# Value products of an attention block made in one unit or in two: a 512-token, 16-head layer on one Trainium2 core

## Chip, core and metric

The kernel runs on one core of one Trainium2 chip. The metric is device time in microseconds (us) of one execution; less is better. All names with an L are lines of the kernel before.

## What is computed

`x` (4 batches of 512 tokens of 256 features) is rotated in fours of features, then goes through a transformer layer with adaptive normalisation. Cut to what matters here:

```
x = _L0_cond_ref(x, theta, phi)                       # a rotation of each four features
emb = silu(_sin_emb(timestep)) @ W_ada + b_ada; scale, shift = split(emb)
x = _ln(x) * (1 + scale) + shift
q, k, v = x @ Wq + bq, x @ Wk + bk, x @ Wv + bv       # 16 heads of 16
scores = einsum('bhqd,bhkd->bhqk', q / 4, k) + attention_bias     # bias: 4 x 16 x 512 x 512 floats
probs = softmax(where(src_mask, -inf, scores))
ctx = einsum('bhqk,bhkd->bhqd', probs, v)
x = x + (ctx @ Wo + bo)
h = _ln(x) * g2 + beta2
out = x + (gelu2(h @ W1 + b1) @ W2 + b2)
```

## The kernel before, in words

Attention is cut into **units**. A unit is one head and 128 query rows against all 512 keys; a batch has 64 of them, counted by `u`, and eight in a row make a **block** (four heads, 256 query rows; `unit`, L307). There are 8 blocks in a batch and 32 in all. A unit passes through the engines so:

- TensorE makes the scores (`qk`, L908) into one of three score banks. It waits until the unit three back has been summed. For the last two units of a block it also adds the mask (L919); for the other six GpSimd adds the mask to the bias in SBUF, two units at a time (`mask_bias`, L530, its operation is L538).
- VectorE adds the bias and finds the row minimum (`sum_max`, L1249, its instructions are L1252).
- ScalarE takes the exponential (`exp`, L715, L717).
- TensorE turns the unit over, four transposes of 128x128 (`turn`, L922, L929), into one of three banks.
- ScalarE (L726) copies five of a block's eight turned units into `probs`, VectorE (L1262) the other three.

When a block's eight units lie in `probs`, TensorE makes the **value products** (`pv`, L932, L940). For each of the four key tiles `k` and each of the four heads `j` it multiplies a V tile of 128x32 with 128x256 probabilities. The four heads write four strips of 32 partitions of `bank_ctx`, half of bank `bank_c`; the key tiles are summed there. These sixteen products use the array as four strips of 32 columns; scores, transposes and projections use it whole. The profile counts two matmuls and two weight loads for each product (float32), so `x32` for a block. ScalarE copies the result out (`copy_ctx`, L732), TensorE turns it back (`ctx_turn`, L944, L947) into the other half of `bank_c`, VectorE divides (`denominator`, `divide`, L1266, L1277).

No scheduler sets the order. Each engine runs a loop over `u` that is written out by hand, and constants say how many units after a block's end something is done (`block_at`, L319). TensorE's loop is `batch` (L973): in unit `u` it issues the scores of `u + 2`, the turn of `u - 2`, then what is due. With `PV_AT = 4` the value products of a block stand in the fifth unit of the next one, with `CTX_TURN_AT = 7` the turn back three units later. ScalarE copies the result out in the sixth unit after the block's end (`COPY_AT = 6`). What else is due in TensorE's loop:

- in units 5 and 13 the back turn of the batch before (`back_turn`, L950, L960), two units later its output projection (`project_out`, L964, L969), which VectorE then adds to `X` (`residual`, L1287);
- from unit 11 or 16 to unit 37 the projections of the next batch: its four slices are turned (L847), and value and query (`value_and_query`, L872, in units 19, 24, 29, 34) and key (`key_and_turn`, L879, in units 22, 27, 32, 37) are made (L862, L855).

VectorE adds the projections' bias (L1191, L1205). They are then split into bfloat16 parts by ScalarE (`cast_first`, `cast_second`, L692, L696) and GpSimd (`first_rest`, `second_rest`, L420, L427). GpSimd's loop holds these between its mask operations, in a fixed order, with two scalings (L544, L550) and an addition (L556; two of them in the first batch) of 128x1024. Bias arrives by DMA from SyncE's queue in a ring of five slots of four units.

After attention a feed-forward stage runs (units of 512 tokens, L1036 and L1052); the change does not touch it. The last block's value products stand outside the loop (L1062).

In this text a block's value products are numbered 0 to 31 in order of time; 0 to 6 lie in batch 0's units 12 to 60, 7 in unit 4 of batch 1's loop, 8 to 14 in its units 12 to 60, and so on.

Of the kernel before, what the change touches and what calls it, by code (L numbers as in the profile page):

```python
# [20 lines left out]
NT = S // P  # L21
# [36 lines left out]
for side in range(2):  # L58
    for part in range(3):
        at = [i for i, term in enumerate(TERMS) if term[side] == part]  # L60
# [16 lines left out]


ACT_LAG, DVE_LAG = 3, 4
PV_AT, COPY_AT, CTX_TURN_AT, DENOM_AT, DIVIDE_AT = 4, 6, 7, 10, 10  # L80
V_COPY_AT = 9
XT_AT, VQ_BIAS_AT, K_BIAS_AT = 1, 2, 1
CAST_AT, REST_AT, CAST2_AT, REST2_AT = 2, 4, 5, 8
# [25 lines left out]
def rotate_then_attend_then_feed_forward(nc, x, theta, phi, timestep, bias, mask, w_ada, b_ada, wq, bq, wk, bk,  # L109
                                         wv, bv, wo, bo, w1, b1, w2, b2, g2, beta2, const, out):  # L110
    with ExitStack() as ctx:
# [3 lines left out]
        def sem(name):  # L115
            return ctx.enter_context(nc.semaphore(name))
# [155 lines left out]
        pv_done = sem("pv_done")  # L272
# [70 lines left out]
        def await_copy(eng, b, u):  # L343

            if by_dve(u):
                eng.wait_ge(copied_dve, b * (UNITS // 8 * len(DVE_COPIES)) + dve_copies(u))
            else:
                eng.wait_ge(copied_act, b * (UNITS // 8 * (8 - len(DVE_COPIES))) + u + 1 - dve_copies(u))
# [481 lines left out]
        def _(pe):  # L830
# [55 lines left out]
            for t in range(NT):  # L886
                pe.wait_ge(normed, t + 1)
                for c in range(NC):
                    mm = pe.transpose(bank_of[t][:, P * c:P * c + P], X[:, t, P * c:P * c + P], ident)
# [18 lines left out]
            def qk(b, u):  # L908
                blk, j, q = unit(u)
                g = blk // 2  # L910
                pe.wait_ge(summed, b * UNITS + u - NSB + 1 + FREE_S)
                if u % 16 == 0:
                    pe.wait_ge(stacked[g % 2], (b * 2 + g // 2 + 1) * (MOVES * 16))
                mm = pe.matmul(s_bank(b, u)[:, :], stack_q[:, g % 2, j, P * q:P * q + P], stack_k[:, g % 2, j, :],  # L914
                               start=True, stop=not on_pe(b, u))
                if on_pe(b, u):
                    at = b * NT + q
                    mask = mask_add[:, at, :] if isinstance(b, int) else mask_add[:, bass.ds(at, 1), :].rearrange("p o k -> p (o k)")
                    mm = pe.matmul(s_bank(b, u)[:, :], ident_half[:, :], mask, start=False, stop=True)  # L919
                mm.then_inc(qk_done, 1)  # L920

            def turn(b, u):  # L922
                pe.wait_ge(exped, b * UNITS + u + 1)
                if u >= NTB:
                    await_copy(pe, b, u - NTB)
                elif b > 0:
                    await_copy(pe, b - 1, UNITS + u - NTB)
                for k in range(NT):
                    mm = pe.transpose(t_bank(b, u)[:, P * k:P * k + P], scores[:, u % NSC, P * k:P * k + P], ident)  # L929
                mm.then_inc(turned, 1)  # L930

            def pv(b, blk):  # L932

                await_copy(pe, b, 8 * blk + max(DVE_COPIES))
                await_copy(pe, b, 8 * blk + 7)
                pe.wait_ge(ctx_norm, b * HALVES + blk + FREE_1)
                pe.wait_ge(v_moved, b + 1)
                for k in range(NT):
                    for j in range(4):
                        mm = pe.matmul(bank_ctx[VW * j:VW * j + VW, :], V[:, k, 4 * (blk // 2) + j, :],  # L940
                                       probs[:, blk % 2, j, k, :], start=(k == 0), stop=(k == NT - 1))
                mm.then_inc(pv_done, 1)

            def ctx_turn(b, blk):  # L944
                pe.wait_ge(ctx_out, b * HALVES + blk + 1 + FREE_C)
# [27 lines left out]
            def batch(b, first, last):  # L973
                for u in range(UNITS):
                    blk, p = u // 8, u % 8

                    if u + LEAD < UNITS:
                        qk(b, u + LEAD)
                    elif not last:
                        qk(b + 1, u + LEAD - UNITS)  # L980
                    if u > 1:
                        turn(b, u - 2)
                    elif not first:
                        turn(b - 1, UNITS + u - 2)

                    for what, at in ((ctx_turn, CTX_TURN_AT), (pv, PV_AT)):
                        of = block_at(u, at)
                        if of is not None and of >= 0:
                            what(b, of)
                        elif of is not None and not first:  # L990
                            what(b - 1, HALVES + of)
                    for i, at in enumerate(OUT_AT):
                        if u == at and not first:
                            back_turn(b - 1, i)
                        if u == at + 2 and not first:
                            project_out(b - 1, i)
                    if not last and u == TURN_AT[b]:
                        first_turn(b + 1)
                    if not last and u in VQ_AT:
                        t = VQ_AT.index(u)  # L1000
                        value_and_query((b + 1) * NT + t, t, b + 1)
                    if not last and u in K_AT:
                        t = K_AT.index(u)
                        key_and_turn((b + 1) * NT + t, t)
# [8 lines left out]
            for b in range(1, B):  # L1013
                batch(b, False, b == B - 1)
# [418 lines left out]
```

## Time and profile before

| | |
|---|---|
| median of 3 runs | 497.43 us (497.39 to 499.18) |
| profiled execution, own time | 499.12 us |
| its span, first to last instruction | 497.3 us |
| granted TensorE clock, mean over the span | 0.986 |
| busy: TensorE, ScalarE, VectorE, GpSimd | 439.0, 353.7, 343.0, 293.0 us |
| value products (L940), all 32 blocks | 61.9 us busy |
| attention, from the first value products to the last | 65.89 to 390.00 us |

A span is that of one profiled execution. A row's idle time in brackets is the idle time of its engine just before it, and behind the arrow stands what ended it; "issue" there means that the profile shows no releaser. Busy shares are means over stages with different limits.

### The profile page before, as it was taken

The page shows a single profiled execution, that of the slowest core. Times are in us where ns is not written, and L with a number is a line of the kernel's source. Part 1 is how long each engine was busy: PE and PEld are TensorE (multiplying, and loading weights), DVE is VectorE, ACT ScalarE, POOL GpSimd, SP SyncE. Part 2 cuts the span into 40 slices and gives each one's busy share as a digit, 9 for nine tenths or more (in the row PEclk, how much of TensorE's full clock was granted, in tenths as well). Part 3 has the DMA queues.
Part 4 walks back from the last instruction along what each step waited for, and adds up shares of the span by engine and source line. Part 5 has one row for each costly group of instructions (what it writes and reads, how often), then busy time and mean ns, then how long its engine had stood idle before and what let it go on. Part 6 is the DMA issues. An engine that isn't in the chain of part 4 may idle for free.

```text
span 497.3 us, 10095 instructions
## 1 busy us (share of the span) xinstructions
PE 439.0 (88%) x3357; PEld 330.0 (66%) x3390; DVE 343.0 (69%) x980; ACT 353.7 (71%) x609; POOL 293.0 (59%) x245
## 2 busy tenths in 40 slices
PE   2882899998979999898999988988999789999997
PEld 1560568765656777566678756666676677888885
DVE  5475877777857768867776887769898656364542
ACT  5274896789877668988857899887999663627170
POOL 2029094799998079999906999887695341010000
PEclk9997799999999999999999999999999999999999
DMA  7967899759998666899975689998870200000001
GB/s 246 354 221 188 226 283 316 244 187 303 330 301 261 225 188 214 264 321 310 327 243 161 215 280 300 321 326 289 259 288 1 86 0 23 21 22 21 21 23 42
DMA packets 71303, 102.58 MB, mean 206 GB/s; under 512 B 4566, under 2 KB 37846, under 8 KB 71254
## 3 DMA queue, kind: packets, MB, share of 16 engines
q1 hardware_dynamic: 70818, 101.56, 65.4%
q10 hardware_dynamic: 436, 0.39, 0.4%
q8 instruction: 27, 0.44, 0.4%
q14 instruction: 22, 0.18, 0.1%
HBM read 87.26 MB, written 14.68 MB: 205 GB/s over the span
## 4 chain that ended last, share of the span: by engine, by line
PE 51%; POOL 14%; ACT 12%; DVE 10%; issue 10%; DMA 1%; DVEq 0%; ACTq 0%; POOLq 0%
PE bank_t L929 9%; POOL ring L538 8%; PE bank_c L940 7%; PE bank_s L914 7%; PE bank_t L1036 6%; ACT scores L717 5%; PE bank_m L855 4%; PE bank_m L969 2%; PE bank_c L1052 2%; PE bank_m L862 2%; POOL scores L563 2%; PE bank_m L1052 2%; ACT probs L726 2%; DVE scores L1252 2%; PE bank_s L1036 2%
## 5 line engine op out<-in xcount | busy, mean ns | idle before, releaser
L1252 DVE CUSTOM_DVE_ANT_0 scores<-bank_s,ring 128x512 f32<-128x512 f32 x256 | 169.7, 685 | 64.6 <-PE bank_s L914 28.3
L717 ACT ACTIVATE scores<-scores,row_low 128x512 f32<-128x512 f32 x256 | 177.9, 720 | 44.8 <-DVE row_low L1252 42.9
L538 POOL TENSOR_TENSOR ring<-ring,mask_add 128x1024 f32<-128x1024 f32 x90 | 193.5, 2150 | 0.0
L929 PE MATMUL bank_t<-cst,scores 128*128 128x128 f32 x1024 | 154.7, 274 | 7.2 <-ACT probs L726 3.8
L929 PEld LDWEIGHTS bank_t<-cst,scores 128*128 128x128 f32 x1024 | 126.5, 142 | 41.1 <-ACT scores L717 9.3
L914 PE MATMUL bank_s<-stack_k,stack_q 96*128 96x512 bf16 x256 | 99.8, 390 | 20.1 <-DVE row_low L1252 10.0
L726 ACT ACTIVATE probs<-bank_t 128x512 f32<-128x512 f32 x160 | 93.8, 586 | 7.5 <-PE bank_t L929 7.5
L1262 DVE COPY probs<-bank_t 128x512 f32<-128x512 f32 x96 | 65.8, 686 | 0.5 <-PE bank_t L929 0.5
L940 PE MATMUL bank_c<-probs,V 128*32 128x256 f32 x1024 | 61.9, 382 | 1.5 <-issue 1.5
L914 PEld LDWEIGHTS bank_s<-stack_k,stack_q 96*128 96x128 bf16 x256 | 25.2, 98 | 41.4 <-DVE row_low L1252 24.5
L940 PEld LDWEIGHTS bank_c<-probs,V 128*32 128x32 f32 x1024 | 30.2, 109 | 23.2 <-issue 6.5
L804 ACT ACTIVATE g_now<-bank_t,b_col 128x512 f32<-128x512 f32 x24 | 16.5, 691 | 36.6 <-PE bank_t L1036 36.6
L1373 DVE TENSOR_TENSOR gT_parts<-g_now,gT_parts 128x512 fp32r<-128x512 f32 x32 | 22.5, 717 | 24.5 <-ACT gT_parts L795 24.4
L420 POOL TENSOR_TENSOR qk_rest<-qk_full,parts 128x512 f32<-128x512 f32 x12 | 14.0, 1164 | 42.1 <-issue 36.1
L1036 PE MATMUL bank_t<-hT_parts,w_parts 128*128 128x512 f32 x144 | 34.9, 393 | 2.4 <-ACT g_now L804 1.4
L634 POOL TENSOR_TENSOR X<-X,b_row 128x1024 f32<-128x1024 f32 x4 | 9.5, 2378 | 44.5 <-DVE h_now L1344 44.5
L1036 PEld LDWEIGHTS bank_t<-hT_parts,w_parts 128*128 128x128 f32 x144 | 26.6, 188 | 8.6 <-ACT g_now L804 1.9
L855 PE MATMUL bank_m<-xT,w_qk 128*128 128x128 f32 x208 | 28.0, 279 | 0.0
L855 PEld LDWEIGHTS bank_m<-xT,w_qk 128*128 128x128 f32 x208 | 26.6, 195 | 0.9
L535 POOL TENSOR_TENSOR pool_spare<-eps 128x1 f32<-128x1 f32 x90 | 18.2, 203 | 11.6 <-DMA ring<-in_fside_Bx16xSxS 11.5
L1052 PE MATMUL bank_c<-w_parts,gT_parts 128*128 128x512 f32 x64 | 23.6, 407 | 1.3 <-DVE o_sb L1368 1.3
L563 POOL TENSOR_SCALAR scores<-probs,sincos 128x256 f32<-128x256 f32 x4 | 5.8, 1456 | 30.2 <-DVE parts L427 30.2
(138 smaller groups left out, 588.4 us busy)
## 6 DMA issues: line engine op xcount, KB each, us to landing
ring<-in_fside_Bx16xSxS SPq DMA_DIRECT2D x128, 512.0 KB, 6.7
stack_q<-term_rows SPq DMA_DIRECT2D x16, 384.0 KB, 4.6
stack_k<-term_rows SPq DMA_DIRECT2D x16, 384.0 KB, 6.2
term_rows<-parts SPq DMA_DIRECT2D x14, 384.0 KB, 5.5
term_rows<-parts SPq DMA_DIRECT2D x14, 256.0 KB, 5.3
term_rows<-parts SPq DMA_DIRECT2D x17, 128.0 KB, 5.1
probs<-in_x SPq DMA_DIRECT2D x4, 512.0 KB, 9.6
w_raw<-in_L_cond_W SPq DMA_DIRECT2D x2, 1024.0 KB, 6.8
```

What stands on the lines that cost most here:

```text
L538: pool.tensor_tensor(src, src, mask_add[:, bass.ds(b * NT + q, 2), :], ALU.add).then_inc(masked, 1)
L717: act.activation(scores[:, u % NSC, :], scores[:, u % NSC, :], ACT.Exp, scale=-1.0, bias=row_low[:, u % NSC:u % NSC + 1]).then_inc(exped, 1)
L726: act.activation(probs_of(u), t_bank(b, u)[:, :].rearrange("p (k q) -> p k q", k=NT), ACT.Copy)\
L855: mm = pe.matmul(bank[:, at + P * m:at + P * m + P], w_qk[:, c, P * n:P * n + P], xT[:, t % 2, c, :], start=(c == 0), stop=(c == NC - 1))
L914: mm = pe.matmul(s_bank(b, u)[:, :], stack_q[:, g % 2, j, P * q:P * q + P], stack_k[:, g % 2, j, :], start=True, stop=not on_pe(b, u))
L929: mm = pe.transpose(t_bank(b, u)[:, P * k:P * k + P], scores[:, u % NSC, P * k:P * k + P], ident)
L940: mm = pe.matmul(bank_ctx[VW * j:VW * j + VW, :], V[:, k, 4 * (blk // 2) + j, :], probs[:, blk % 2, j, k, :], start=(k == 0), stop=(k == N ...
L1036: mm = pe.matmul(ff_bank(f)[:, :], w1_parts[:, i, c, P * f:P * f + P], hT_parts[:, j, c, :], start=(c == 0 and n == 0), stop=(c == NC - 1 ...
L1052: pe.matmul(bank[:, :], gT_parts[:, 0, f, P * t:P * t + P], w2_parts[:, f, :, :].rearrange("p i d -> p (i d)"), start=(f == 0), stop=False)
L1252: dve.tensor_tensor_reduce(out=scores[:, u % NSC, :], in0=s_bank(b, u)[:, :], in1=ring[:, slot_of(b, c), u % 4 // 2, u % 2, :], scale=-1.0 ...
L1262: dve.tensor_copy(probs_of(u), t_bank(b, u)[:, :].rearrange("p (k q) -> p k q", k=NT)).then_inc(copied_dve, 1)
L1373: dve.tensor_tensor(gT_parts[:, 1, f, :], g_now[:, f % 4, :], gT_parts[:, 0, f, :], ALU.subtract)\
```

## The change

The sixteen products of a block are made in two halves: the eight of key tiles 0 and 1 in the same place as before, the eight of key tiles 2 and 3 one unit later. Between them stand the scores of the next unit and the turn of another. Each half waits for the same four semaphores; `pv_done` is raised behind the second half alone. The last block's products, outside the loop, stay together (`ks` has its default there).

```diff
-PV_AT, COPY_AT, CTX_TURN_AT, DENOM_AT, DIVIDE_AT = 4, 6, 7, 10, 10
+PV_AT, PV2_AT, COPY_AT, CTX_TURN_AT, DENOM_AT, DIVIDE_AT = 4, 5, 6, 7, 10, 10
...
-            def pv(b, blk):
+            def pv(b, blk, ks=range(NT)):
...
-                for k in range(NT):
+                for k in ks:
                     for j in range(4):
                         mm = pe.matmul(bank_ctx[VW * j:VW * j + VW, :], V[:, k, 4 * (blk // 2) + j, :],
                                        probs[:, blk % 2, j, k, :], start=(k == 0), stop=(k == NT - 1))
-                mm.then_inc(pv_done, 1)
+                if ks[-1] == NT - 1:
+                    mm.then_inc(pv_done, 1)
+
+            def pv_soon(b, blk):
+                pv(b, blk, range(NT // 2))
+
+            def pv_late(b, blk):
+                pv(b, blk, range(NT // 2, NT))
...
-                    for what, at in ((ctx_turn, CTX_TURN_AT), (pv, PV_AT)):
+                    for what, at in ((ctx_turn, CTX_TURN_AT), (pv_soon, PV_AT), (pv_late, PV2_AT)):
```

What stands in TensorE's queue around the value products of a block inside a batch (these are products 5), before:

```order
L929 MATMUL bank_t<-cst,scores 128x128 x4
L940 MATMUL bank_c<-probs,V 32x256 x16
L914 MATMUL bank_s<-stack_k,stack_q 128x512
L919 MATMUL bank_s<-mask_add,ident_half 128x512
L929 MATMUL bank_t<-cst,scores 128x128 x4
L914 MATMUL bank_s<-stack_k,stack_q 128x512
L929 MATMUL bank_t<-cst,scores 128x128 x4
```

The same place after the change:

```order
L929 MATMUL bank_t<-cst,scores 128x128 x4
L940 MATMUL bank_c<-probs,V 32x256 x8
L914 MATMUL bank_s<-stack_k,stack_q 128x512
L919 MATMUL bank_s<-mask_add,ident_half 128x512
L929 MATMUL bank_t<-cst,scores 128x128 x4
L940 MATMUL bank_c<-probs,V 32x256 x8
L914 MATMUL bank_s<-stack_k,stack_q 128x512
L929 MATMUL bank_t<-cst,scores 128x128 x4
```

One unit's scores with their mask and one turn have moved between the halves; the scores of the unit after that stand behind all sixteen products, as before.

At the start of batch 1's loop (products 7), TensorE's queue holds before:

```order
L940 MATMUL bank_c<-probs,V 32x256 x16
L914 MATMUL bank_s<-stack_k,stack_q 128x512
L919 MATMUL bank_s<-mask_add,ident_half 128x512
L929 MATMUL bank_t<-cst,scores 128x128 x4
L960 MATMUL bank_m<-cst,ctx_tok 128x128 x4
L914 MATMUL bank_s<-stack_k,stack_q 128x512
```

And after the change (L967 is the back turn, L960 before):

```order
L940 MATMUL bank_c<-probs,V 32x256 x8
L914 MATMUL bank_s<-stack_k,stack_q 128x512
L919 MATMUL bank_s<-mask_add,ident_half 128x512
L929 MATMUL bank_t<-cst,scores 128x128 x4
L940 MATMUL bank_c<-probs,V 32x256 x8
L967 MATMUL bank_m<-cst,ctx_tok 128x128 x4
L914 MATMUL bank_s<-stack_k,stack_q 128x512
```

The second half stands behind that unit's scores and ahead of the back turn. On the other engines and on the DMA queues the program's order is the same as before.

## Rows read from the trace of the kernel before

**Rows 1.** The page: busy time by engine; the chain's shares by engine.

```profile
PE 439.0 (88%) x3357; PEld 330.0 (66%) x3390; DVE 343.0 (69%) x980; ACT 353.7 (71%) x609; POOL 293.0 (59%) x245
...
PE 51%; POOL 14%; ACT 12%; DVE 10%; issue 10%; DMA 1%; DVEq 0%; ACTq 0%; POOLq 0%
```

**Rows 2.** Windows: us, busy time of each engine, clock, DMA share, GB/s.

```profile
166.19:178.16 11.97, 11.91 (x108) 9.75 (x109) 8.03 (x25) 8.00 (x15) 3.40 (x3) 1.00 0.51 160
178.16:191.27 13.11, 12.79 (x110) 10.28 (x110) 9.01 (x28) 9.79 (x18) 10.33 (x10) 1.00 0.71 216
191.27:228.99 37.72, 33.83 (x310) 23.55 (x313) 30.32 (x91) 34.44 (x64) 37.72 (x31) 1.00 0.89 286
...
365.96:374.39 8.43, 7.99 (x76) 5.71 (x76) 7.29 (x23) 7.81 (x15) 6.72 (x6) 1.00 0.53 193
```

**Rows 3.** Timeline, TensorE, ends of one block's value products, in narrow windows.

```profile
374.19 0.27 PE L929 MATMUL bank_t<-cst,scores 128*128 128x128 f32 x1
374.39 0.62 PE L940 MATMUL bank_c<-probs,V 128*32 128x256 f32 x5
...
375.93 0.40 PE L940 MATMUL bank_c<-probs,V 128*32 128x256 f32 x4
376.26 0.39 PE L914 MATMUL bank_s<-stack_k,stack_q 96*128 96x512 bf16 x1
```

**Rows 4.** Timeline, TensorE, one block of the last batch.

```profile
365.96 1.93 PE L940 MATMUL bank_c<-probs,V 128*32 128x256 f32 x32
367.83 0.39 PE L914 MATMUL bank_s<-stack_k,stack_q 96*128 96x512 bf16 x1
...
368.71 0.38 PE L914 MATMUL bank_s<-stack_k,stack_q 96*128 96x512 bf16 x1
...
373.42 0.39 PE L914 MATMUL bank_s<-stack_k,stack_q 96*128 96x512 bf16 x1 [0.38 <-DVE row_low L1252]
```

**Rows 5.** Timeline, VectorE, the same block.

```profile
368.47 0.69 DVE L1252 CUSTOM_DVE_ANT_0 scores<-bank_s,ring 128x512 f32<-128x512 f32 x1 [1.11 <-PE bank_s L919]
...
369.13 0.69 DVE L1252 CUSTOM_DVE_ANT_0 scores<-bank_s,ring 128x512 f32<-128x512 f32 x1
...
373.28 0.08 DVE L1252 DVE_READ_ACCUMULATOR2_ANT row_low<- 128x1 f32 x1
```

**Rows 6.** Timeline, ScalarE, the same block.

```profile
368.97 0.60 ACT L726 ACTIVATE probs<-bank_t 128x512 f32<-128x512 f32 x1 [0.48 <-PE bank_t L929]
```

**Rows 7.** The chain that ended last, start of batch 2's loop.

```profile
231.90 0.45 PE bank_m L960 x4
...
234.83 1.73 PE bank_m L969 x8
```

**Rows 8.** Timeline, start of batch 1's loop (products 7).

```profile
142.08 0.69 DVE L1252 CUSTOM_DVE_ANT_0 scores<-bank_s,ring 128x512 f32<-128x512 f32 x1 [4.11 <-issue]
...
142.84 0.39 PE L914 MATMUL bank_s<-stack_k,stack_q 96*128 96x512 bf16 x1 [1.90 <-DVE row_low L1252]
...
143.72 0.60 PE L960 MATMUL bank_m<-cst,ctx_tok 128*128 128x128 f32 x4
```

**Rows 9.** Timeline, start of batch 2's loop (products 15).

```profile
230.37 0.08 DVE L1252 DVE_READ_ACCUMULATOR2_ANT row_low<- 128x1 f32 x1
...
231.73 0.60 PE L960 MATMUL bank_m<-cst,ctx_tok 128*128 128x128 f32 x4
```

**Rows 10.** Timeline, VectorE, two sums that wait long in batch 1.

```profile
185.16 0.69 DVE L1252 CUSTOM_DVE_ANT_0 scores<-bank_s,ring 128x512 f32<-128x512 f32 x1 [1.47 <-PE bank_s L914]
...
220.68 0.69 DVE L1252 CUSTOM_DVE_ANT_0 scores<-bank_s,ring 128x512 f32<-128x512 f32 x1 [1.89 <-issue]
```

**Rows 11.** Timeline, GpSimd, the mask operations of those two units.

```profile
182.89 2.14 POOL L538 TENSOR_TENSOR ring<-ring,mask_add 128x1024 f32<-128x1024 f32 x1
...
218.37 2.17 POOL L538 TENSOR_TENSOR ring<-ring,mask_add 128x1024 f32<-128x1024 f32 x1
```

## The prediction

> **What bounds the kernel now.** Start with the page [rows 1]: TensorE is busy 88% of the span, no other engine over 71%, and half of the chain that ended last is TensorE's. A mean hides that blocks differ, so cut attention at the starts of the value products and read the windows [rows 2]. Three kinds show.
>
> - *TensorE full.* From 166.19 to 178.16 it is busy 11.91 of 11.97 us: a projection stretch. Whatever is added to its queue there is paid.
> - *GpSimd full.* From 191.27 to 228.99 GpSimd is busy 37.72 of 37.72 us and TensorE leaves 3.9 idle. VectorE's sums there wait for masks: one begins at 220.68 after 1.89 us of idleness [rows 10], the mask operation begun at 218.37 having taken 2.17 [rows 11].
> - *A loop.* From 365.96 to 374.39 nobody is full: TensorE idles 0.44, ScalarE 0.62, GpSimd 1.71, VectorE 1.14, in a block of 8.43 us.
>
> The loop needs the timelines. TensorE starts a block's value products at 365.96, the next unit's scores at 367.83 and the scores after those at 368.71 [rows 4]. VectorE has no work for 1.11 us, sums from 368.47, again from 369.13, and is then busy without a stop until the row minimum of 373.28 (+0.08) [rows 5]. TensorE has run ahead, finds no free score bank and waits for just that minimum: its scores begin at 373.42 [rows 4], then a turn, and the next value products at 374.39 [rows 3]. So the loop is: VectorE from its *second* sum after the products (369.13) to 373.36, TensorE from 373.42 to the *second* scores after the next products, and from there to the sum that reads them. The second scores start at 368.71 and the sum that reads them at 369.13, 0.42 later; the first take 0.64 with their mask (367.83 to 368.47). The first sum would be over 0.61 after it began, at 369.08: the second scores bound the loop, by a little, and the change leaves them behind all sixteen products.
>
> **What a second group costs TensorE.** No product is added or taken away; the array changes from whole to strips and back once more. Entry: the last transpose begins at 374.19 and the first product at 374.39, 0.20 later [rows 3]; a transpose followed by its like has a pitch of 0.11 (a turn and the scores after it are 0.44 apart for four). So 0.09 extra. Inside: four products run side by side in a wave, two matmul records each, eight waves in a block. The row of five records from 374.39 ends at 375.01; its last, 0.38 long, began at 374.63, so the first wave takes 0.24. The last begins at 375.93: six more pitches in 1.30, 0.22 each. Exit: from 375.93 to the next scores at 376.26 are 0.33 [rows 3]. Half a group of four waves is 0.24 + 2 x 0.22 + 0.33 = 1.00 to 1.01. Two halves are 2.00 to 2.02, against 1.87 (374.39 to 376.26) for all together: +0.14. With the second entry **0.23 us for each split block**. It could be 0 only if the gaps came with the last products and not with the change of shape, and 0.53 if each of the second half's two ends cost the whole of a visible gap (0.20 + 0.33). I take 0.23, since both shapes of neighbour, a turn before and scores behind, are those that the second half has in 19 of 31 blocks (6 have a back turn behind it, 6 a projection). The four semaphore waits are issued once more; they were met a unit earlier, and I cost them at nothing, as the entry of 0.20 already has four such waits in it.
>
> The Trainium skill has a rule against this change: "Mode switching requires drain" (TensorEngine Tiling (Array Packing), Key Properties). The gaps of rows 3 agree that a switch is not free. TensorE: Matmul & The Clock Gate (Step-by-step: what each phase is for) gives the drain as about 128 cycles; at 2.4 GHz an estimate from that page is 0.05 us a switch, 0.11 a block, and the sum below would end at +3.3 us in place of +5.0.
>
> **Where 0.23 is paid.** 31 blocks are split (products 31 stand outside the loop).
>
> - Products 23 to 30 (batch 3's loop): the path runs through both halves to the second scores. +0.23 each, 8 blocks. Products 23 and 24, like 8 and 16, have a back turn behind them; there the chain goes on through it to the output projection (231.90 and 234.83 in the like place of batch 2 [rows 7]), so the delay is kept.
> - Products 0, 1; 8, 9; 16, 17 (batches' first projection stretches, TensorE full or in the chain): +0.23 each, 6 blocks.
> - Products 2, 10, 18: the next sums wait for GpSimd. At 185.16 one begins after 1.47 idle [rows 10]; its mask operation started at 182.89 and took 2.14 [rows 11]. GpSimd's operations there hang on ScalarE, which hangs on sums from before these products. TensorE idles 0.32 in that block (12.79 of 13.11 [rows 2]), enough for 0.23. Nothing.
> - Products 3 to 6, 11 to 14, 19 to 22: GpSimd full. The 1.89 us that VectorE waits before 220.68 swallow what came before. Without that cover it would be 12 x 0.23 = 2.8 us. The key projection of the fourth slice also comes 0.23 later at the head of each such stretch, under the same cover.
>
> Sum so far: 14 x 0.23 = 3.2 us.
>
> **Two places where half the group moves behind a wait.** This is a queue effect, not a price of switching. Products 7 lie in a gap: VectorE waits 4.11 us for a mask, the sum begins at 142.08, and only when it is done do the next scores begin, at 142.84, after 1.90 us in which TensorE does nothing [rows 8]. All sixteen products ran ahead of that, hidden. Now eight of them stand behind those scores and ahead of the back turn, which ScalarE waits for in order. The back turn began at 143.72, 0.44 after the turn ahead of it (143.28). Now eight products begin 0.52 after that turn (0.44 - 0.11 + 0.20, rounded; 0.44 is the turn's own time with its last pitch of 0.11) and take 1.00, so the back turn begins at 144.80: **+1.08**. Products 15: the scores that follow the first half need the minimum that is ready at 230.45 [rows 9], while the first half is done at 229.99 (begun at 228.99). They start at 230.51 (0.06 after a minimum, as at 373.42). The turn begins 0.45 later as at 143.28 against 142.84, at 230.96, and the back turn 1.52 after it: 232.48 in place of 231.73 [rows 9], **+0.75**. At products 23 the minimum is early and only the 0.23 counted above falls due. At 14 the same shift meets VectorE's queue and adds 0.1 at most, hidden by that engine's next wait for a mask.
>
> Sum: 3.2 + 1.1 + 0.7 = **+5.0 us**. The profiled execution took 499.12 us with a span of 497.3, and this makes 504.1 and 502.3. Against the median of the runs shown, 497.43, which lies 1.7 below the profiled one, it makes **502.4 us**, 1.0% more.
>
> **Rivals.**
>
> - *The stalls absorb it.* TensorE idles 0.44 in a block of the loop, more than 0.23; if ScalarE or the bias transfers end the loop and not the second scores, only the stretches with TensorE full pay: 6 x 0.23 = 1.4, so 498.8. For it: TensorE does wait in that block. Against: the wait lies inside the loop of rows 4 and 5, and what comes later ahead of it shifts it. 12%.
> - *Faster, by ScalarE.* After the products ScalarE waits 0.48 us for a turn (before 368.97 [rows 6]). That turn now comes ahead of the second half, some 0.9 us earlier, and VectorE's first sum too. If ScalarE and not VectorE sets the loop, the nine blocks that look like rows 4 to 6 or have more work for it (products 4, 12, 13, 21, 25 to 29) each give up to 0.48, 4.3 us; the full stretches take 1.4 back: 494.5. It decides where the wait before 373.42 ends on ScalarE's work. For it: ScalarE is busy 7.81 of 8.43 us. Against: that wait ends on VectorE's minimum [rows 4], and the second sum can't start earlier. 8%.
> - *No cover.* If GpSimd's start itself moves with each block, all 31 pay: 31 x 0.23 = 7.1, and 0.85 and 0.52 more at 7 and 15, 8.5 in all, so 505.9. For it: GpSimd's splits hang on ScalarE. Against: between 191 and 229 it has no idle time at all. 8%.
> - *Only the queue effect is missing* (TensorE's 0.23 right, 7 and 15 at 0.23): 16 x 0.23 = 3.7, 501.1. 12%. *Only the switch is cheap* (0.1 a block): 14 x 0.1 + 1.7 = 3.1, 500.5; in the range.
>
> **How the numbers follow.** My forecast has 60%; its own range is 500.9 to 504.6 (0.12 or 0.38 a block, half way from 0.23 to the ends 0 and 0.53). What a measurement here can tell from no change is about 0.5%, 2.5 us, so slower means above 499.9. The forecast, the missing queue effect and the missing cover lie there: 0.60 + 0.12 + 0.08, less 0.06 for prices at the low end. Absorbed and that low end: 0.18. Faster: 0.08. The range of 8 in 10 leaves out the case of a gain and that of no cover, and reaches to near the absorbed case: 499.3 to 504.8.
>
> **What would show it.** The profile after should have two groups of 16 records a block, each 1.0 us to the next instruction and each entered with a gap of 0.20; the blocks at 358 to 383 at 8.66 us in place of 8.43; VectorE's idleness in such a block split into a piece near 0.2 and one near 1.1; the back turn at the start of batch 1's loop 1.5 us behind the turn ahead of it in place of 0.44; the stretch of products 11 to 14 as long as before, within 0.3 us. I am wrong if the loop's blocks stay at 8.43 or shrink, or if ScalarE ends TensorE's waits there.

## The result

The changed kernel takes **503.33 us** (median; 503.21 to 503.38), the kernel before 497.61 us beside it (497.39 to 499.18). The ratio is 1.0109, with a 95% interval of 1.0094 to 1.0124: slower, by more than twice the 0.5% that a measurement can tell here.

The two lines of the page that answer to [rows 1]; the profiled execution took 503.29 us, with a span of 501.5 and a mean clock of 0.985:

```profile
PE 448.3 (89%) x3390; PEld 324.9 (65%) x3390; DVE 343.1 (68%) x980; ACT 356.1 (71%) x609; POOL 293.0 (58%) x245
...
PE 59%; POOL 15%; DVE 9%; ACT 8%; issue 7%; DMA 1%; DVEq 0%; SPq 0%; ACTq 0%; POOLq 0%
```

VectorE's and GpSimd's work is the same, TensorE is busy 9.3 us longer, and its share of the chain rose from 51 to 59%. Of the 9.3 only some 5.5 are new time; the rest stands where TensorE used to wait. The page can't say where, so the same four stretches as in [rows 2], from one start of value products to another (columns as there):

```profile
167.64:179.85 12.21, 12.21 (x109) 9.60 (x109) 8.02 (x25) 8.10 (x15) 3.41 (x3) 1.00 0.49 151
179.85:192.97 13.12, 13.12 (x112) 10.16 (x111) 9.02 (x28) 9.80 (x18) 10.32 (x10) 1.00 0.72 215
192.97:230.80 37.83, 35.18 (x313) 22.94 (x313) 30.44 (x91) 34.79 (x64) 37.83 (x31) 1.00 0.92 295
369.85:378.52 8.67, 8.29 (x77) 5.57 (x76) 7.33 (x23) 8.03 (x15) 6.09 (x6) 1.00 0.52 183
```

The projection stretch grew from 11.97 to 12.21. The next one stayed (13.11, now 13.12) and has used up the 0.32 that TensorE had free. The GpSimd stretch grew by 0.11, although TensorE's busy time in it grew by 1.35. The loop's block grew from 8.43 to 8.67.

TensorE's timeline in that block of the loop, against [rows 3, 4]:

```profile
369.85 1.07 PE L940 MATMUL bank_c<-probs,V 128*32 128x256 f32 x16
370.85 0.39 PE L914 MATMUL bank_s<-stack_k,stack_q 96*128 96x512 bf16 x1
371.08 0.38 PE L919 MATMUL bank_s<-mask_add,ident_half 128*128 128x512 bf16 x1
371.30 0.60 PE L929 MATMUL bank_t<-cst,scores 128*128 128x128 f32 x4
371.83 1.07 PE L940 MATMUL bank_c<-probs,V 128*32 128x256 f32 x16
372.83 0.39 PE L914 MATMUL bank_s<-stack_k,stack_q 96*128 96x512 bf16 x1
...
377.55 0.39 PE L914 MATMUL bank_s<-stack_k,stack_q 96*128 96x512 bf16 x1 [0.38 <-DVE row_low L1259]
...
378.52 0.42 PE L940 MATMUL bank_c<-probs,V 128*32 128x256 f32 x4
```

VectorE's, against [rows 5] (the sum is L1259 now):

```profile
371.50 0.69 DVE L1259 CUSTOM_DVE_ANT_0 scores<-bank_s,ring 128x512 f32<-128x512 f32 x1 [0.25 <-PE bank_s L919]
...
373.26 0.69 DVE L1259 CUSTOM_DVE_ANT_0 scores<-bank_s,ring 128x512 f32<-128x512 f32 x1 [1.06 <-PE bank_s L914]
...
377.41 0.08 DVE L1259 DVE_READ_ACCUMULATOR2_ANT row_low<- 128x1 f32 x1
```

Each half takes 1.00 us to the scores behind it. The transposes at 371.30 are followed by the second half 0.53 later and not 0.44. The second scores after the block's first product began come 2.98 later (372.83 less 369.85); they came 2.75 later before (368.71 less 365.96). The first sum now starts 0.86 us earlier in the block (1.65 against 2.51 after the products' start), and nothing comes of it: the second starts 3.41 after, where it was 3.17, and everything from there to the next products is as long as before (5.26 from that sum, both times). TensorE still waits 0.38 for the row minimum.

The start of batch 1's loop, TensorE's timeline, against [rows 8]:

```profile
139.31 1.07 PE L940 MATMUL bank_c<-probs,V 128*32 128x256 f32 x16
143.02 0.39 PE L914 MATMUL bank_s<-stack_k,stack_q 96*128 96x512 bf16 x1 [2.64 <-DVE row_low L1259]
...
143.47 0.60 PE L929 MATMUL bank_t<-cst,scores 128*128 128x128 f32 x4
144.00 1.07 PE L940 MATMUL bank_c<-probs,V 128*32 128x256 f32 x16
145.00 0.66 PE L967 MATMUL bank_m<-cst,ctx_tok 128*128 128x128 f32 x4
```

TensorE's idle time in the gap grew from 1.90 to 2.64 us: the half group that used to fill it now stands behind it. The back turn is 1.53 behind the start of the turn ahead of it, before 0.44. ScalarE absorbs about 0.1 of that: before the change it was still busy with another copy until 144.53, although the back turn was done at 144.32. Counted from the end of the gap, the next block's products come 0.99 later.

All 31 distances from one start of value products to the next, changed less before, and what is left:

| products | forecast | measured |
|---|---|---|
| 0, 1; 8, 9; 16, 17 | 6 x 0.23 = 1.38 | 0.24, 0.24; 0.28, 0.24; 0.29, 0.24 = 1.53 |
| 2, 10, 18 | 0 | 0.01 |
| 3 to 6; 11 to 14; 19 to 22 | 0 | 0.11; 0.12; 0.51 |
| 7 and 15 | 1.08 + 0.75 = 1.83 | 0.86 + 0.70 = 1.57 (unrounded) |
| 23 to 30 | 8 x 0.23 = 1.84 | 0.29 + 0.29 + 5 x 0.24 (1.21 unrounded) - 0.22 = 1.57 |
| after products 31 | 0 | 0.04 |
| sum | 5.0 | 5.5 (5.46 unrounded) |

In this table the block of products 22 is taken against a control (below). In the profiled execution of before it was 0.98 us longer than it usually is, for this row of TensorE's timeline:

```profile
310.47 0.38 PE L914 MATMUL bank_s<-stack_k,stack_q 96*128 96x512 bf16 x1 [0.82 <-DMA stack_k<-term_rows]
```

The first scores of batch 3 waited for the transfer of their inputs. The changed kernel's execution has no such wait, and it began its products 0.29 earlier. So the two spans differ by only 4.2 us (5.46 - 0.98 - 0.29), while the medians differ by 5.7.

### The profile page after: what moved, and what is told of

Same layout as the page of the kernel before. It is cut to its first block, busy times and chain, and to the rows that moved or that the text cites. A ratio compares the mean times of both kernels' runs of the same rounds, so it can differ in the third digit from the quotient of the medians.

```text
span 501.5 us, 10190 instructions
## 1 busy us (share of the span) xinstructions
PE 448.3 (89%) x3390; PEld 324.9 (65%) x3390; DVE 343.1 (68%) x980; ACT 356.1 (71%) x609; POOL 293.0 (58%) x245
## 4 chain that ended last, share of the span: by engine, by line
PE 59%; POOL 15%; DVE 9%; ACT 8%; issue 7%; DMA 1%; DVEq 0%; SPq 0%; ACTq 0%; POOLq 0%
PE bank_t L929 11%; PE bank_c L940 10%; POOL ring L538 7%; PE bank_s L914 7%; PE bank_t L1043 6%; PE bank_m L855 5%; ACT scores L717 3%; PE bank_m L862 3%; PE bank_m L976 2%; PE bank_c L1059 2%; POOL scores L563 2%; PE bank_m L1059 2%; PE bank_s L919 2%; PE bank_s L1043 2%; DVE scores L1259 2%
## 5 line engine op out<-in xcount | busy, mean ns | idle before, releaser
L1259 DVE CUSTOM_DVE_ANT_0 scores<-bank_s,ring 128x512 f32<-128x512 f32 x256 | 170.0, 685 | 62.9 <-PE bank_s L914 34.8
L940 PE MATMUL bank_c<-probs,V 128*32 128x256 f32 x1024 | 68.3, 385 | 1.3 <-issue 1.3
L940 PEld LDWEIGHTS bank_c<-probs,V 128*32 128x32 f32 x1024 | 27.0, 109 | 22.9 <-issue 11.2
L420 POOL TENSOR_TENSOR qk_rest<-qk_full,parts 128x512 f32<-128x512 f32 x12 | 14.0, 1164 | 45.5 <-issue 39.4
L919 PE MATMUL bank_s<-mask_add,ident_half 128*128 128x512 bf16 x76 | 30.5, 401 | 0.0
```

Source lines behind the costliest of these rows:

```text
L1259: dve.tensor_tensor_reduce(out=scores[:, u % NSC, :], in0=s_bank(b, u)[:, :], in1=ring[:, slot_of(b, c), u % 4 // 2, u % 2, :], scale=-1.0 ...
```

## The experiments

The theory: leaving the whole array for strips and coming back once more costs 0.24 us. It is paid where TensorE or the loop through the second scores sets the pace, and hidden where GpSimd does. At the start of batches 1 and 2 half a group has moved from a gap into the path. The rivals: the price belongs to a second group, its waits and its start, and not to the shape; the 0.86 and 0.70 us have another source; the loop closes elsewhere. Most differences in the medians here are small against their spread, so the distances in the profiles carry the argument, and the medians say whether they agree. All kernels are the changed one with the edit shown, except where said. The kernel before ran beside each at 497.4 to 497.6 us.

**Control.** The kernel before, unchanged, once more.

> The kernel before, unchanged, for a second profile of it. The profiled execution shown of it took 499.12 us (span 497.3), 1.5 us over the median of its runs, and has a wait of 0.8 us for a transfer of score rows at 310.47. Theory: most executions lack that, so the span here is 495.6 to 496.0 where the time is 497.4 to 497.8, and the distances between value products in the last batch stay 8.43 us. Rival: the span is 497.3 again and the time outside the span differs.

It took 497.67 us, with a span of 495.9. Every distance is that of before within 0.07 us, but for products 22 (8.43, not 9.41). Its block of the loop, in windows:

```profile
372.99:381.42 8.43, 7.99 (x77) 5.71 (x77) 7.28 (x23) 7.81 (x15) 5.83 (x4) 1.00 0.01 2
```

What follows: against this span the change costs 5.6 us, and the transfer wait is no part of it.

**Two groups in one unit.** Same semaphore waits, same two groups, nothing between them.

```diff
-PV_AT, PV2_AT, COPY_AT, CTX_TURN_AT, DENOM_AT, DIVIDE_AT = 4, 5, 6, 7, 10, 10
+PV_AT, PV2_AT, COPY_AT, CTX_TURN_AT, DENOM_AT, DIVIDE_AT = 4, 4, 6, 7, 10, 10
```

> Both halves stand in the same unit, one behind the other, with all semaphore waits issued twice. Theory (the cost is the change of the array's shape): no change against the kernel before, 497.4 to 497.9 us, loop blocks 8.43 us, no gap between the halves. Rival (the cost lies in a group's start, its waits or its first wave): half or all of 0.23 us a block comes back, 14 blocks, 499.0 to 500.8 us.

It took 498.25 us (496.82 to 499.46), ratio 1.0005 (0.9989 to 1.002). The loop's block in windows:

```profile
363.50:371.93 8.43, 7.99 (x77) 5.70 (x76) 7.29 (x23) 7.81 (x15) 7.94 (x7) 1.00 0.74 269
```

It is 8.43 with TensorE busy 7.99, as in the control, and the waves of four products go on at 0.22 us across the border of the halves. A second group with its four waits costs nothing, so the 0.24 belongs to the work that stands between the halves. That work differs from the products in shape and in kind (scores are bf16), and the traces part the two. Where the array stays whole, going from float32 transposes to bf16 scores costs nothing (0.11 us a transpose, the last before scores too). Where the shape changes it costs in both kinds: products begin 0.31 us after a bf16 mask matmul whose successor otherwise begins after 0.22 (368.94 and 369.25 in the kernel with early scores below), and four float32 transposes behind products take 0.49 (145.00 to 145.49 above) and not 0.44. That 0.05, on top of the exit towards scores, fits the 0.28 to 0.29 of products 8, 16, 23 and 24. So it is the change of shape. What in it takes the time is not shown.

**Products 7, 15 and 23 whole.** This takes away what moved behind the gap, and leaves the rest.

```diff
+            def split(b, blk):
+                return blk < HALVES - 1
...
-                pv(b, blk, range(NT // 2))
+                pv(b, blk, range(NT // 2) if split(b, blk) else range(NT))
...
-                pv(b, blk, range(NT // 2, NT))
+                if split(b, blk):
+                    pv(b, blk, range(NT // 2, NT))
```

> As the changed kernel, but the products that lie in unit 4 of the next batch's loop (7, 15, 23) stay together. Theory (half of them had moved behind a wait): 1.1 + 0.75 + 0.23 = 2.1 us less than the changed kernel's 503.3, so 501.2 us, and the back turn at batch 1's start 0.44 us behind its turn again. Rival (no queue effect, the 0.23 us of switching alone): 0.7 us less, 502.6.

It took 501.87 us (500.46 to 502.39), ratio 1.0068 (1.0043 to 1.0092), 1.5 less than the change. TensorE's timeline at the start of batch 1's loop:

```profile
138.72 1.93 PE L940 MATMUL bank_c<-probs,V 128*32 128x256 f32 x32
142.42 0.39 PE L914 MATMUL bank_s<-stack_k,stack_q 96*128 96x512 bf16 x1 [1.77 <-DVE row_low L1263]
...
142.87 0.60 PE L929 MATMUL bank_t<-cst,scores 128*128 128x128 f32 x4
143.30 0.60 PE L971 MATMUL bank_m<-cst,ctx_tok 128*128 128x128 f32 x4
```

The back turn is 0.43 behind its turn again; products 7 to 8 take 13.87 us (the change 14.87), 15 to 16 11.87 (12.58), 23 to 24 11.87 (12.16), and the loop's blocks stay at 8.67. The three sum to 2.0 in the profile; the medians show 1.5, and this kernel's own profile has the transfer wait in batch 3. So the queue effect sits where the theory puts it and is about of its size.

**Split in batch 3's loop alone** (products 24 to 30). `split` and its uses are those of the edit above, with another line in it.

```diff
+                return b == B - 1 and blk < HALVES - 1
```

> Only products 24 to 30 (batch 3) are split. Theory (each pays 0.24 us in the loop): 7 x 0.24 = 1.7 us over the kernel before, 499.2 us, blocks there 8.67 us. Rival (stalls absorb it, TensorE idles 0.44 us in such a block): 497.5 us, blocks 8.43 us.

It took 498.55 us (497.89 to 499.05), ratio 1.001 (0.9998 to 1.0023). A block of the loop and the last one, in windows:

```profile
355.94:364.61 8.67, 8.23 (x76) 5.57 (x76) 7.33 (x23) 8.03 (x15) 8.09 (x8) 1.00 0.94 341
381.96:388.93 6.97, 5.65 (x63) 3.83 (x63) 4.38 (x14) 6.78 (x13) 0.00 (x0) 1.00 0.45 150
```

The first is the change's loop block (8.67), in a kernel that differs nowhere before products 24. The second is shorter than the control's 7.18 by 0.21. The blocks' sum is +1.28, since I had not reckoned with the gain of the last block; the medians' difference is 0.9. The time lies between the two that I had written down and could not part them alone; the blocks of 8.67 do.

**Split under GpSimd's cover alone** (products 3 to 6, 11 to 14, 19 to 22).

```diff
+                return b < B - 1 and 3 <= blk < HALVES - 1
```

> Only products 3 to 6, 11 to 14 and 19 to 22 are split, those in the stretches where GpSimd is full. Theory (covered): within 0.3 us of the kernel before, 497.2 to 497.8 us. Rival (no cover): 12 x 0.24 = 2.9 us more, 500.3.

It took 498.33 us (497.74 to 499.78), ratio 1.0014 (1.0004 to 1.0025). The stretch of products 11 to 14, in windows:

```profile
190.67:228.52 37.85, 35.19 (x314) 22.94 (x313) 30.43 (x91) 34.80 (x64) 37.85 (x31) 1.00 0.89 287
```

It is 37.85 us, against 37.72 in [rows 2] and 37.83 for the change, with GpSimd full to the last. Inside it the four blocks give +0.33, -0.30, +0.24 and -0.15, and from there to products 8 nothing is left of it in batch 0. In batch 2 the last two blocks add 0.24 each with no stretch behind them to swallow it: the cover holds for ten of the twelve, and that is the +0.5 of the table. It took 0.8 us more than the kernel before beside it (497.57), where I had expected at most 0.3: mostly the two blocks without cover, which I had missed.

**Three groups** (8, 4 and 4 products, in units 4, 5 and 6): one more switch, and a test whether the loop hangs on the second scores, since now only twelve of the products stand ahead of them.

```diff
-PV_AT, PV2_AT, COPY_AT, CTX_TURN_AT, DENOM_AT, DIVIDE_AT = 4, 5, 6, 7, 10, 10
+PV_AT, PV2_AT, PV3_AT, COPY_AT, CTX_TURN_AT, DENOM_AT, DIVIDE_AT = 4, 5, 6, 6, 7, 10, 10
...
-                pv(b, blk, range(NT // 2, NT))
+                pv(b, blk, range(2, 3))
+
+            def pv_last(b, blk):
+                pv(b, blk, range(3, 4))
```

> The sixteen products in three groups, eight, four and four, in units 4, 5 and 6. A group more costs TensorE another 0.24 us in each of 31 blocks. Theory (what counts in the loop is what stands ahead of the second scores): these now have twelve products ahead of them and not sixteen, so the loop's blocks fall from 8.67 to where TensorE is full, 8.45 to 8.5 us, while the full stretches pay 0.47 in place of 0.24; in all 502.0 us, 1.3 less than the changed kernel. Rival (each group costs the same wherever it stands): 497.5 + 2 x 3.2 + 1.8 = 505.7.

It took 504.26 us (502.89 to 506.62), ratio 1.0141 (1.012 to 1.0162), more than I expected. A block of the loop, in windows:

```profile
361.50:370.13 8.63, 8.53 (x77) 5.42 (x76) 7.51 (x23) 7.70 (x15) 8.47 (x7) 1.00 0.89 316
```

TensorE is busy 8.53 of 8.63 us, so the loop is nearly as long as TensorE's own work: busy time is 7.99 in the control, 8.29 with one more switch, 8.53 with two. The earlier second scores gave 0.04 and not the 0.2 that I expected. VectorE now waits once more at a later sum, 0.18 us at 375.32, for scores that stand behind the third group. So this run does not decide whether the loop hangs on the second scores. The stretches with TensorE full paid 0.48 to 0.58 each against the control, about as expected, and products 7 to 8 took 15.75 us and not 13.99, of which the granted clock is a part (last section).

**Scores ahead of the products.** From unit 16 on, in the kernel before, with the products whole: the next scores ahead of them and the second scores right behind, ahead of two turns.

```diff
-                    if u + LEAD < UNITS:
-                        qk(b, u + LEAD)
-                    elif not last:
-                        qk(b + 1, u + LEAD - UNITS)
...
+                    for n in {5: (3,), 6: ()}.get(p if u >= 16 else 0, (2,)):
+                        scores_of(u + n)
...
+                    for n in {4: (3,)}.get(p if u >= 16 else 0, ()):
+                        scores_of(u + n)
```

> Value products whole, as in the kernel before, but from unit 16 of each batch on the scores of the next unit are made ahead of the products and the scores after those right behind them, ahead of two turns. Theory (VectorE's second sum closes the loop): it comes 0.44 us earlier, products 25 to 30 gain up to 0.44 each until TensorE is full: 8.0 us a block, 2.6 us in all, 494.9. Rival (ScalarE or transfers close the loop): 497.5, blocks 8.43.

It took 501.01 us (499.67 to 502.64), ratio 1.007 (1.0054 to 1.0085): slower, where I had expected 494.9. TensorE, then VectorE, after the products of a block of the loop:

```profile
371.12 0.39 PE L914 MATMUL bank_s<-stack_k,stack_q 96*128 96x512 bf16 x1
371.34 1.04 PE L929 MATMUL bank_t<-cst,scores 128*128 128x128 f32 x8
...
371.55 0.69 DVE L1258 CUSTOM_DVE_ANT_0 scores<-bank_s,ring 128x512 f32<-128x512 f32 x1 [0.72 <-PE bank_s L914]
...
372.49 0.69 DVE L1268 COPY probs<-bank_t 128x512 f32<-128x512 f32 x1 [0.24 <-PE bank_t L929]
```

The turn that this copy needs, in the kernel before:

```profile
368.93 0.60 PE L929 MATMUL bank_t<-cst,scores 128*128 128x128 f32 x4
```

The second sum does come early, at 371.55. But VectorE is then done by 372.24 and waits until 372.49 for a turn to copy, the second four of the eight transposes. That turn stands where it stood: it begins at 371.78, 3.94 us after TensorE's wait for the row minimum ended (367.84), and in the kernel before at 368.93, 3.94 after the same point (364.99). The copy begins 4.65 after that point and not 4.75 (369.74), and the loop's block falls by just this 0.10, from 8.43 to 8.33. TensorE idles 0.12, still waiting for the minimum. So the second scores do bound the loop, and a second path, through the second turn to VectorE's copy, lies 0.1 us behind; my account of the loop had missed that one. Elsewhere it lost: counted between the sums of every eighth unit, a distance in the middle of batches 0 to 2 rose from 10.24 to 11.3, and each batch's end from 9.14, 9.10 and 8.43 to 10.1, 10.06 and 10.25. At the end of batch 2 the early scores of the next batch wait 1.87 us for the transfer of their inputs, ahead of turns that were ready; at the other two ends they wait 1.60 and 1.56 us, ahead of the products, for a row minimum whose sum waits for GpSimd's mask. In the middle of batch 1 GpSimd, which doesn't idle there in the control, stands still for 0.74 us before its split of a key projection (L420 at 198.17), so that the masks behind it come late; what it waits for there the profile doesn't show, and I have not settled it.

**The same with the change** (both scores ahead of the second half, from unit 16).

```diff
+                    for n in {5: (2, 3), 6: ()}.get(p if u >= 16 else 0, (2,)):
+                        scores_of(u + n)
```

> As the changed kernel, but from unit 16 on the second scores stand ahead of the turn and of the second half. Theory (the second scores close the loop): the loop's blocks fall from 8.67 to TensorE's own work, 8.2 to 8.3 us, six blocks, 2.4 us less than the changed kernel: 500.9. Rival (switching costs wherever the halves stand and nothing is won by order): 503.3, blocks 8.67.

It took 507.89 us (506.36 to 508.93), ratio 1.0216 (1.0203 to 1.023), 7 us more than the 500.9 that I expected. It loses in the same places (11.3 to 11.4 in the middles, 10.30 and 10.51 at the ends of batches 0 and 2), and the loop's block is 8.62, not 8.2 to 8.3. TensorE idles 0.28 of it. What VectorE waits for there:

```profile
376.93 0.69 DVE L1275 COPY probs<-bank_t 128x512 f32<-128x512 f32 x1 [1.00 <-PE bank_t L929]
```

It is the second path again: the turn for this copy now stands behind the second half. The early scores gain nothing, since that path has all sixteen products and the price of the switch ahead of it.

**Halves two units apart.** One more unit lies between them: 8 products in unit 4, 8 in unit 6.

```diff
-PV_AT, PV2_AT, COPY_AT, CTX_TURN_AT, DENOM_AT, DIVIDE_AT = 4, 5, 6, 7, 10, 10
+PV_AT, PV2_AT, COPY_AT, CTX_TURN_AT, DENOM_AT, DIVIDE_AT = 4, 6, 6, 7, 10, 10
```

> As the changed kernel, but the second half stands two units behind the first: the second scores and the turn behind them now have eight products ahead of them and not sixteen. Theory (the loop is closed by whichever comes later of the second scores and the turn after them): both come 0.6 to 0.9 us earlier, so the loop's blocks fall to TensorE's own work, 8.2 to 8.3 us in place of 8.67; blocks with a back turn gain too, since it no longer has a half ahead of it; the full stretches still pay 0.24 a block. In all 1 to 3 us below the kernel before: 494.5 to 496.5. Rival (a half costs 0.24 wherever it stands): 503.3 less what the queue effect at products 7 and 15 cost, 501.5.

It took 497.16 us (494.77 to 499.91), ratio 0.9992 (0.997 to 1.0014), not told apart from the kernel before, and 0.7 above the range that I expected. The second scores and the turn behind them are ahead of the second half now, and the loop's block is 8.39, below the control's 8.43 but not the 8.2 to 8.3 that I expected, with TensorE idle 0.09. Its blocks with a back turn gained far more, 11.15 in place of 11.87. Part was given back where TensorE is full (0.23 to 0.34 a block at products 0, 1, 9 and 17), and part at batch 1's start, as two windows show:

```profile
140.00:144.00 4.00, 1.84 (x11) 1.42 (x12) 2.60 (x8) 1.86 (x4) 4.00 (x5) 0.92 0.96 248
144.00:148.00 4.00, 4.00 (x30) 2.31 (x29) 2.54 (x7) 2.55 (x6) 4.00 (x4) 0.66 1.03 351
```

The granted clock is 0.92, then 0.66, after TensorE had idled 2.70 us in that gap, until 142.16: for part of these stretches it stood at the lower level, 1.2 GHz. Products 7 to 8 took 15.53 us, in the next kernel 13.94. This profile also has a transfer wait at batch 3's start, of 1.31 us.

**Two units apart, but whole where TensorE is full** (products 0, 1, 2, 9, 10, 17 and 18 whole). The constants are those of the kernel above, and `split` has this line:

```diff
+                return b == B - 1 or blk > 2 or (blk == 0 and b > 0)
```

> As e8_two_apart, but products 0, 1, 2, 9, 10, 17 and 18, those in the stretches where TensorE is full, stay together in unit 4. Theory: these 5 blocks on the path (0, 1, 9, 17 and at times 2) give back 0.24 us each, so 0.9 to 1.2 us less than e8_two_apart. Rival: the same as e8_two_apart.

It took **494.63 us** (493.45 to 496.12), ratio 0.9945 (0.9924 to 0.9967), faster than the kernel before and the changed one. Against the kernel above, the blocks at products 0, 1, 9 and 17 gave back 1.2 us, as expected. The medians differ by 2.5 us; the profile above has the lower clock and the transfer wait besides, which this one lacks. TensorE's timeline at the block of products 24, first the control, then this kernel:

```profile
329.35 0.60 PE L960 MATMUL bank_m<-cst,ctx_tok 128*128 128x128 f32 x4
...
332.01 0.44 PE L947 MATMUL bank_c<-cst,ctx_raw 128*128 128x128 f32 x2 [0.74 <-ACT ctx_raw L732]
```

```profile
325.77 0.60 PE L971 MATMUL bank_m<-cst,ctx_tok 128*128 128x128 f32 x4
326.21 0.38 PE L914 MATMUL bank_s<-stack_k,stack_q 96*128 96x512 bf16 x1
326.43 0.60 PE L929 MATMUL bank_t<-cst,scores 128*128 128x128 f32 x4
326.96 1.07 PE L940 MATMUL bank_c<-probs,V 128*32 128x256 f32 x16
...
328.62 0.38 PE L958 MATMUL bank_c<-cst,ctx_raw 128*128 128x128 f32 x2
```

And ScalarE's copy behind the back turn, the control, then this kernel:

```profile
329.99 0.60 ACT L737 ACTIVATE ctxT<-bank_m 128x512 f32<-128x512 f32 x1 [1.30 <-PE bank_m L960]
```

```profile
326.41 0.60 ACT L737 ACTIVATE ctxT<-bank_m 128x512 f32<-128x512 f32 x1 [0.43 <-PE bank_m L971]
```

ScalarE used to wait 1.30 us for the back turn, behind sixteen products, and then TensorE waited 0.74 for ScalarE. With only half of the products ahead of the back turn and the other half behind it, ScalarE waits 0.43 and TensorE not at all. That is the change's queue effect in reverse: the change put the half directly ahead of the back turn (ScalarE's wait there is 1.59), this puts it behind.

**Two apart at the back turns alone** (products 7, 8, 15, 16, 23, 24 and 25). The edit is shown against the kernel above.

```diff
-                return b == B - 1 or blk > 2 or (blk == 0 and b > 0)
+                return blk == HALVES - 1 or (blk == 0 and b > 0) or (blk == 1 and b == B - 1)
```

> Two units apart as in e8_two_apart, but only for the products with a back turn behind them (7, 8, 15, 16, 23, 24) and for products 25; all others stay together in unit 4. Theory (the gain of e9 lies in the back turn, which no longer has all sixteen products ahead of it: 0.7 us at each of 8, 16, 23, 24, 0.2 at 15, 0.6 at 25, and next to nothing in the plain loop): 3 to 3.5 us below the kernel before, 494.0 to 494.6 us. Rival (e9's gain comes from the loop and the stretches where GpSimd is full): above 496.5 us.

It took 495.62 us (492.94 to 496.96), ratio 0.9951 (0.9928 to 0.9974). The block of products 24 in windows, the control, then this kernel:

```profile
326.61:338.47 11.86, 10.37 (x88) 7.67 (x88) 8.66 (x26) 8.50 (x16) 8.43 (x9) 1.00 1.07 326
```

```profile
323.48:334.63 11.15, 10.40 (x89) 7.53 (x89) 8.67 (x26) 8.62 (x16) 9.07 (x8) 1.00 1.08 317
```

Between the sums of every eighth unit four such distances lose 0.72 each, one 0.18 and one 0.60: 3.7 us. The loop's blocks are 8.43, as in the control. By the interval of the ratio it is 1.3 to 3.6 us faster than the kernel before. The median is 1.8 below that kernel's, where I expected 3 to 3.5. It is not told apart from the kernel above it (1.6 to 3.8 us faster by its interval), in whose profile the same blocks are shorter by as much. So most of that kernel's gain lies in the blocks around the back turns. Its executions spread over 4 us, more than its profile explains; the profiled one (493.27) is among the short ones, so the 3.7 is what the blocks give and not what the median shows.

## Why the prediction was right, and where it was off

- **The price of a second group**, 0.23 us, from the gaps at the ends of the old one: measured 0.24 in the loop and in the projection stretches, 0.28 to 0.29 where a back turn stands behind the second half. Two groups in one unit cost nothing, which puts it on the change of shape. The Trainium skill (TensorE: Matmul & The Clock Gate, Step-by-step: what each phase is for) has a drain of about 128 cycles, from which an estimate for two switches at 2.4 GHz is 0.11 us a block. The measured 0.24 is more than double that, and the measurement decides.
- **The loop.** VectorE's second sum after the products closes it, and the first may come 0.86 us earlier for nothing: as forecast, 8.67 and not 8.66. What the prediction had not seen is that a path through the second turn to VectorE's copy ends within 0.1 us of it. It did not matter for this change, which delays both alike. It is why the kernel with early scores won 0.1 us a block and not 0.44; that it came out slower has its reason outside the loop.
- **The cover.** 0.01, 0.11 and 0.12 where I had forecast nothing. In batch 2 it gave out at the end, +0.51: products 21 and 22 have an 8.43 block ahead of a loop that doesn't wait for GpSimd, and the +0.24 of each stays. That step was wrong in its reach, by 0.5 us.
- **The queue effect.** The back turn at batch 1's start came 1.09 later against the turn ahead of it (forecast 1.08), and 0.86 of it reached the next products: ScalarE had a copy to finish, and the products themselves stood 0.12 later against the gap. At batch 2's start the distance grew by 0.70, against 0.75. Keeping these products whole gave both back. The term was 0.3 us too large in sum.
- **The last block** gained 0.22, where I had 0.23 lost. There no sum follows; ScalarE ends the wait, and the earlier turn helps it: its idle time in that block fell from 0.5 to 0.2. So the rival that looked for a gain through ScalarE holds in one block of 31, as the traces read; no run tests it by itself. In the loop TensorE's wait ends on VectorE, as before.
- **The sum.** 5.5 us by blocks, against a forecast of 5.0; the medians differ by 5.7, and 502.4 was 0.9 below 503.33. That the sum came so close is in part luck: the cover was 0.7 too small, the price 0.3 over all blocks, and against that the queue effect and the last block were forecast 0.3 and 0.4 too dear. About 0.5 of the 0.9 is in the terms above. The rest is in the base: an execution starts up to 1.5 us sooner or later (the sum of unit 3 at 52.1 to 53.5 us over the profiles) and has or has not the transfer wait.

## What to carry over

A wait for an engine is also a place where other work is hidden. Moving a piece of work by one unit adds no instruction, yet here it moved half a group out of a gap of 1.9 us and in front of what another engine waited for. Before a group is cut, price each change of the array's shape from the gaps at its ends, multiply by the places where that queue is in the path, and look for a place where the second part comes behind the instruction that others wait for and not ahead of it. A loop can have a second path close behind the first, here 0.1 us: ask what the next bound gives before counting on the whole of a gain.

## What the runs showed of the hardware

Sixteen products in two groups of eight with nothing between them cost no more than in one group; with scores and a turn between them 0.24 us. Of that, 0.09 lies at the entry (the first product begins 0.20 after a transpose's start, where another transpose begins 0.11 after it). The first wave of four products takes 0.02 more than the others, and the rest, 0.11 to 0.13, lies at the exit: the scores begin 0.33 after the last wave, where another wave begins 0.22 after it.

The granted clock can fall to the level of 1.2 GHz for a few microseconds in the middle of a kernel. In the profiles of the three-group kernel and of the first with halves two apart this followed the gap at batch 1's start, in which TensorE idled 2.69 and 2.70 us. The clock did not fall in the gap but 1.7 and 1.2 us after its end (143.89 and 142.16), with TensorE at work again. The windows of the three-group kernel:

```profile
140.00:144.00 4.00, 1.31 (x19) 0.53 (x18) 0.86 (x3) 0.54 (x2) 4.00 (x5) 1.00 0.91 282
144.00:148.00 4.00, 4.00 (x27) 2.52 (x29) 3.10 (x10) 3.17 (x6) 4.00 (x5) 0.69 1.00 250
```

In the faster kernel with halves two apart TensorE idled the same 2.70 us at this place, in the changed one 2.64, and the clock stayed at 1.00 in both. So the length of the gap does not decide alone, and what does is open. TensorE waited for the transfer of batch 3's first inputs in one profile of the kernel before (0.82 us) and not in the other, and by 0.43 to 1.87 us in the profiles of six experiments; what delays it is open as well.
